# The position MLP is spread over steps 0 to 4 with tanh for SiLU, the second-half experts run in step 0, and the causal mask stands earlier on GpSimd's queue

## The chip, the cores and the metric

The kernel runs on one NeuronCore of one Trainium2 chip. The metric is device time in microseconds of one execution; smaller is better.

## The reference, cut to what matters

`x` is (2, 512, 128) and passes through four residual blocks: one mixture of experts and three attention layers.

```python
x = x + moe(x, cond)             # 8 routed experts (top 2) and a shared one, gated by leaky relu
x = x + attn1(x, fside, mask)    # layer 0 here: the (16, 512, 512) bias is an input
x = x + attn2(x, ...)            # layer 1: l2-normed q and k, bias from a position MLP
x = x + attn3(x, ...)            # layer 2: the same with its own weights

def rel_pos_bias(n, w0, b0, g0, w1, b1, g1, w2, b2, dtype):
    pos = jnp.arange(-n + 1, n, dtype=dtype)[:, None]
    h = jax.nn.silu(ln(pos @ w0 + b0, g0))
    h = jax.nn.silu(ln(h @ w1 + b1, g1))
    h = h @ w2 + b2
    idx = i[:, None] - i[None, :] + n - 1
    return jnp.transpose(h[idx], (2, 0, 1))      # (16, n, n), depends on i - j alone
```

Attention is causal, has 16 heads of 64 with one shared key and value head, and one null key and value. The output is `ln(out @ Wo, g_out)`.

## The kernel before

**Staging.** Each attention layer is eight steps (row block of 128 queries, batch), `s = 2 * block + batch`, and a step is 16 heads. The keys seen grow with the block: scores are 128 columns wide in steps 0 and 1, 256 in 2 and 3, 384 in 4 and 5, 512 in 6 and 7. Narrow steps take two heads as one lot. Each head goes TensorE `scores` (L1362), VectorE `logits` (L997, adds the bias, takes the maximum, one custom instruction), ScalarE `exponentials` (L675), TensorE `probs_transposed` (L1378), a copy on ScalarE or VectorE, TensorE `times_values` (L1388). Between the heads stand, at places given by six tables (`TENSOR_AT_NARROW` and so on), the output of the step before (`reciprocals_wide`, `normalize`, `null_weights_t`, `project_output`, `output_stats`, `add_output`) and the input of the next (`input_t`, `project_kvn`, `project_q`, `raw_queries`, `split_keys`, `keys_t`, `queries_t`). Each engine has its own in-order program, written out by hand; semaphores tie them together. A step `(layer, s)` with `s` of 8 or 9 in the code is step 0 or 1 of the next layer.

**GpSimd (POOL)**, per step (L537): second half of `spread_reciprocals` of the step before, `queries` for the next step, `output_rstd`, `input_rstd`, the causal mask `causal(t)` in steps 1, 3 and 5 (it masks the diagonal block of the bias for the block of rows that starts with the next step), `spread_reciprocals`, four `queries_ones`, and in steps 0 and 1 `null_products`, a product over 1024 columns. TensorE's scores wait for `queries_ones`.

**The preamble** (before step 0) loads weights, computes router and experts for all 1024 tokens in two halves (`gate_up`, ScalarE `leaky`, VectorE `gate_times_up`, router, `coefficients_t`, `spread`, VectorE `times_weights`, `down`, VectorE `add_experts`), and the first layer of the position MLP: VectorE L791 makes `pos * w0 + b0`, `position_stats`, POOL `position_rstd`, ScalarE `normalize_positions` (eight activations), TensorE `positions_t`, ScalarE `position_silu` (the Silu activation), TensorE and VectorE `position_hidden`, statistics. The second layer of the MLP and its table (`position_table`) run in step 0, all three `null_outputs` too. TensorE waits for all eight `x_ready` before step 0 (L1467).

**The bias of layers 1 and 2.** `position_table` leaves a (16, 639) table per layer in `m_bias`, on 16 partitions. ScalarE's queue writes it skewed to DRAM, `spread_relative(l)` (L738): 16 heads x 128 rows of 2 KB. Layer 1's goes at the end of step 1, layer 2's at the end of step 3. SyncE's queue reads it back (L406), after every table has been written, at the end of step 5 for layer 1 and of step 7 for layer 2; VectorE waits for it at head 0 of the layer (L1005).

```python
            def relative_bias(l):
                sp.wait_ge(rel_bias_out, 32)
                sp.dma_start(bias[:, l], rel_bias[l].rearrange("h p c -> p h c")).then_inc(bias_in[l], 16)
```

## Time and profile before

| | |
|---|---|
| median of 3 runs | 698.44 us (694.92 to 704.04) |
| the profiled execution | 690.07 us |
| its span, first to last instruction | 688.3 us |
| mean granted TensorE clock | 0.979 |
| TensorE, VectorE, ScalarE, POOL busy | 620.7, 518.7, 466.3, 314.9 us |

Engines run in parallel, so the busy times do not add up. Matmuls are pipelined, and a busy TensorE is not one at its peak. The clock is a share of 2.4 GHz, 0.5 being 1.2 GHz.

### The profile page before, as it was taken

The page shows a single profiled execution, that of the slowest core. Times are in us where ns is not written, and L with a number is a line of the kernel's source. Part 1 is how long each engine was busy: PE and PEld are TensorE (multiplying, and loading weights), DVE is VectorE, ACT ScalarE, POOL GpSimd, SP SyncE. Part 2 cuts the span into 40 slices and gives each one's busy share as a digit, 9 for nine tenths or more (in the row PEclk, how much of TensorE's full clock was granted, in tenths as well). Part 3 has the DMA queues.
Part 4 walks back from the last instruction along what each step waited for, and adds up shares of the span by engine and source line. Part 5 has one row for each costly group of instructions (what it writes and reads, how often), then busy time and mean ns, then how long its engine had stood idle before and what let it go on. Part 6 is the DMA issues. An engine that isn't in the chain of part 4 may idle for free.

```text
span 688.3 us, 13788 instructions
## 1 busy us (share of the span) xinstructions
PE 620.7 (90%) x4190; PEld 463.0 (67%) x4190; DVE 518.7 (75%) x1767; ACT 466.3 (68%) x1321; POOL 314.9 (46%) x372
## 2 busy tenths in 40 slices
PE   7987966998999999889889999999888989999996
PEld 3556644776776777657667777777655766777774
DVE  3763568777767768788898887877888888787763
ACT  2535544677777787677668668787667867868762
POOL 4232245335324244675666355453766465456200
PEclk9999987999999999999999999999999999999999
DMA  6800406986984100600000000000000000000000
GB/s 164 251 5 1 123 0 160 173 98 178 199 116 179 67 0 5 242 1 1 1 1 1 1 1 1 2 1 2 1 1 6 5 4 2 4 6 2 5 1 8
DMA packets 26920, 34.82 MB, mean 51 GB/s; under 512 B 4816, under 2 KB 15440, under 8 KB 26848
## 3 DMA queue, kind: packets, MB, share of 16 engines
q1 hardware_dynamic: 21424, 25.01, 11.2%
q10 hardware_dynamic: 5424, 8.93, 10.2%
q8 instruction: 35, 0.57, 0.3%
q14 instruction: 37, 0.30, 0.1%
HBM read 25.03 MB, written 8.91 MB: 49 GB/s over the span
## 4 chain that ended last, share of the span: by engine, by line
PE 62%; DVE 15%; issue 11%; ACT 9%; POOL 1%; DMA 1%; ACTq 1%; DVEq 0%; POOLq 0%
PE bank L1200 49%; PE bank L1384 10%; ACT probs L681 3%; DVE probs L1014 3%; PE bank L1426 1%; ACT q_n L653 1%; ACT probs_t L695 1%; DVE o_t L1051 1%; DVE k_split L970 1%; ACT o_t L672 1%; ACT bias L604 1%; DMA m_b<-in_b_t 1%; DVE xn L936 1%; DVE values L960 1%; ACT q_stack L664 1%
## 5 line engine op out<-in xcount | busy, mean ns | idle before, releaser
L681 ACT ACTIVATE probs<-probs,neg_max 128x128 f32<-128x128 f32 (+3 forms) x384 | 215.2, 563 | 84.1 <-DVE neg_max L1014 82.8
L1014 DVE CUSTOM_DVE_ANT_0 probs<-bank,bias,neg_null 128x128 f32<-128x128 f32 (+3 forms) x384 | 202.5, 547 | 91.6 <-PE bank L1200 86.6
L1200 PE MATMUL bank<-keys,q_stack 128*128 128x128 f32 (+3 forms) x384 | 155.6, 417 | 11.6 <-issue 10.4
L695 ACT COPY probs_t<-bank 128x512 f32<-128x512 f32 (+2 forms) x216 | 110.9, 515 | 75.7 <-PE bank L1384 75.2
L1384 PE MATMUL bank<-ident,probs 128*128 128x128 f32 x960 | 153.6, 275 | 1.3 <-ACT probs_t L695 0.9
L1200 PE MATMUL bank<-probs_t,values 128*64 128x256 f32 x960 | 125.5, 391 | 12.2 <-DVE o_t L1051 9.0
L1384 PEld LDWEIGHTS bank<-ident,probs 128*128 128x128 f32 x960 | 116.9, 140 | 18.9 <-issue 1.7
L1200 PE MATMUL bank<-keys,q_ones 128*128 128x128 f32 (+3 forms) x384 | 120.3, 325 | 0.0
L1200 PEld LDWEIGHTS bank<-keys,q_stack 128*128 128x128 f32 x384 | 74.5, 194 | 40.5 <-issue 37.0
L1200 PEld LDWEIGHTS bank<-probs_t,values 128*64 128x64 f32 x960 | 61.3, 137 | 49.5 <-issue 20.4
L1200 PEld LDWEIGHTS bank<-keys,q_ones 128*128 128x128 f32 x384 | 74.3, 193 | 11.3 <-issue 11.3
L681 ACT ACTIVATION_READ_ACCUMULATOR probs<-probs,neg_max 128x1 f32 x384 | 74.2, 193 | 0.0
L519 POOL CAST q_ones<-q_stack 64x512 fp32r<-64x512 f32 x96 | 56.0, 611 | 37.8 <-ACT q_stack L664 37.8
L487 POOL TENSOR_TENSOR y_rstd<-y_var,rsqrt_power 128x1 f32<-128x1 f32 x24 | 14.2, 593 | 128.1 <-DVE y_var L1063 128.1
L497 POOL TENSOR_TENSOR r_norm<-sumsq,norm_power 128x9 f32<-128x9 f32 (+1 forms) x32 | 55.2, 1725 | 29.4 <-DVE sumsq L953 28.9
L526 POOL COPY r_b<-r_denom 128x512 f32<-128x512 f32 x48 | 29.4, 612 | 84.3 <-DVE null_w L1043 84.3
L1200 PE MATMUL bank<-ident_r,q_split 128*128 128x128 f32 x384 | 54.8, 280 | 4.6 <-ACT q_stack L664 3.4
L1200 PEld LDWEIGHTS bank<-ident_r,q_split 128*128 128x128 f32 x384 | 47.7, 191 | 11.5 <-issue 11.5
L1200 PE MATMUL bank<-w_o,o_t 128*128 128x128 f32 x384 | 49.6, 284 | 5.0 <-DVE null_wt L1055 4.7
L664 ACT CAST q_stack<-bank 128x512 fp32r<-128x512 f32 x96 | 51.1, 582 | 4.3 <-PE bank L1200 4.1
L1200 PE MATMUL bank<-w_q,xn_t 128*128 128x512 f32 x96 | 52.4, 628 | 0.1
L1200 PEld LDWEIGHTS bank<-w_o,o_t 128*128 128x128 f32 x384 | 45.8, 196 | 9.2 <-DVE o_t L1051 5.5
(153 smaller groups left out, 903.7 us busy)
## 6 DMA issues: line engine op xcount, KB each, us to landing
rel_bias<-m_bias ACTq DMA_DIRECT2D x2, 4096.0 KB, 46.2
bias<-rel_bias SPq DMA_DIRECT2D x2, 4096.0 KB, 14.1
bias<-in_attn_bias SPq DMA_DIRECT2D x1, 4096.0 KB, 35.0
bias<-in_attn_bias SPq DMA_DIRECT2D x1, 3072.0 KB, 29.9
bias<-in_attn_bias SPq DMA_DIRECT2D x1, 2048.0 KB, 9.6
bias<-in_attn_bias SPq DMA_DIRECT2D x1, 1024.0 KB, 11.3
w_q<-in_w_q SPq DMA_DIRECT2D x1, 1024.0 KB, 5.5
x_res<-in_x SPq DMA_DIRECT2D x2, 256.0 KB, 5.7
```

Source lines behind the costliest of these rows:

```text
L487: pool.tensor_tensor(y_rstd[:], y_var[:], rsqrt_power[:, 0:1], ALU.pow).then_inc(y_rstd_ready, 1)
L497: pool.tensor_tensor(r_norm[:, a:b], sumsq[:, a:b], power, ALU.pow).then_inc(norm_ready, 1)
L519: pool.tensor_copy(q_ones[0:DH, b, hs, :], q_stack[0:DH, b, hs, :]).then_inc(q_ones_ready, 1)
L526: pool.tensor_copy(r_b[:, hs, :], r_denom[:, hs].unsqueeze(2).to_broadcast([P, HALF, DH])).then_inc(r_spread, 1)
L604: act.activation(m_h[:, i, :], m_h[:, i, :], ACT.Identity, bias=m_shift[:, i:i + 1], scale=m_rstd[:, i:i + 1]).then_inc(m_norm_ready, 1)
L653: act.activation(squares, misc[half][:], ACT.Square).then_inc(q_sq_sb, 1)
L664: act.copy(q_stack[:, b, hs, :].rearrange("p h c -> p (h c)"), misc[g % 2][:]).then_inc(q_ready, 1)
L681: act.activation(probs[:, i % RING, cols], probs[:, i % RING, cols], ACT.Exp, bias=neg_max[:, s % BATCH, h:h + 1], scale=-1.0, accum_out=s ...
L695: act.copy(probs_t[:, i % T_RING, 0:n * w], probs_t_bank[i % 2][:, 0:n * w]).then_inc(copied_scalar, 1)
L1014: dve.tensor_tensor_reduce(probs[:, i % RING, cols], scores_ps[i % 2][:, cols], part[:, h, :], -1.0, neg_null[:, s % BATCH, h:h + 1], ALU. ...
L1200: return pe.matmul(to, stationary, moving, start=start, stop=stop, skip_group_check=True)
L1384: ins = pe.transpose(probs_t_bank[i % 2][:, P * c:P * (c + 1)], probs[:, i % RING, P * c:P * (c + 1)], ident[:])
```

## The change

- The preamble keeps only the experts of tokens 0 to 511 to the end. The `spread`, `times_weights`, `down` and `add_experts` of the second half run in step 0 (heads 0 to 13, with PSUM banks 4 and 5); TensorE starts step 0 at four `x_ready`.
- The position MLP leaves the preamble. Step 0: `position_inputs` and `position_stats` on VectorE, normalisation on POOL (eight instructions). Step 1: transposes, tanh, silu. Step 2: `position_hidden`, statistics. Step 3: normalisation on ScalarE (heads 5 and 6), transposes, tanh, silu. Step 4: both tables, and at its end both `spread_relative`. All of it shares PSUM bank 5, which `times_values` uses too and waits for.
- SiLU is `u * (tanh(u) + 1)` with the factors 0.5 folded into `m_cols`, `m_w1` and `m_w2`: tanh on ScalarE, one VectorE instruction behind it.
- `null_outputs` 1 and 2 move to steps 5 and 6, `null_products` 1 and 2 to steps 4 and 5, `null_key` to step 1, `null_table` to steps 5 and 6. In step 0 of layer 0 `queries_ones` runs on VectorE.
- `causal` stands ahead of `output_rstd` and `input_rstd`.
- Small loads for the router move from SyncE's queue to ScalarE's, those of `w0`, `b0`, `b1` the other way; `attention_bias(1)` no longer waits for the tables. Warming products are 4 and 1, not 3.

```diff
@@ SyncE
             sp.wait_ge(x_ready, STEPS)
-            sp.wait_ge(m_out_sb, 2)
             attention_bias(1)
@@ POOL
+            def normalize_positions():
+                pool.wait_ge(m_rstd_ready, 1)
+                for i in range(STEPS):
+                    pool.tensor_scalar(m_h[:, i, :], m_h[:, i, :], m_mv[:, i, 0:1], m_rstd[:, i:i + 1],
+                                       ALU.subtract, ALU.mult).then_inc(m_norm_ready, 1)
...
+                if layer == 0 and s == 3:
+                    position_rstd(1)
                 if m.exists():
                     for half in range(2):
                         queries(m, half)
+                if layer == 0 and s == 0:
+                    position_rstd(0)
+                    normalize_positions()
+                if layer == 0 and s == 5:
+                    null_products(2)
+                if layer == 0 and s % 2 == 1 and s // 2 + 1 < ROWS:
+                    causal(s // 2 + 1)
                 if s >= 1:
                     output_rstd(Step(layer, s - 1))
                 if after.exists():
                     input_rstd(after)
-                if layer == 0 and s % 2 == 1 and s // 2 + 1 < ROWS:
-                    causal(s // 2 + 1)
                 spread_reciprocals(Step(layer, s), 0)
...
-                if layer == 0 and s < LAYERS - 1:
-                    null_products(s + 1)
+                if layer == 0 and s == 4:
+                    null_products(1)
@@ ScalarE
+            def position_tanh(stage, l):
 
                 act.wait_ge(m_t_ps, 2 * stage + l + 1)
+                act.wait_ge(m_scaled, 1)
+                act.activation(m_h[:, ROWS * l:ROWS * (l + 1), :].rearrange("p s c -> p (s c)"), bank[5][:], ACT.Tanh,
+                               scale=m_cols[:, 2 * stage + l:2 * stage + l + 1]).then_inc(m_tanh, 1)
...
-                    elif h == 1:
-                        normalize_positions(1)
-                    elif h == 4:
-                        for l in range(2):
-                            position_silu(1, l)
+                    if layer == 0 and s in (1, 3) and h in (10, 13):
+                        position_tanh(s // 2, (h - 10) // 3)
+                    if layer == 0 and s == 3 and h in (5, 6):
+                        normalize_positions(h - 5)
...
-            act.wait_ge(m_out_sb, 2)
-            spread_relative(0)
             for layer in range(LAYERS - 1):
                 for s in range(BEFORE_LOOP, BEFORE_LOOP + STEPS):
                     step(layer, s)
-                    if (layer, s) == (0, 3):
-                        spread_relative(1)
+                    if (layer, s) == (0, 4):
+                        act.wait_ge(m_out_sb, 2)
+                        for l in range(2):
+                            spread_relative(l)
@@ VectorE
+            def position_silu(stage, l):
+                dve.wait_ge(m_tanh, 2 * stage + l + 1)
+                to = m_h[:, ROWS * l:ROWS * (l + 1), :].rearrange("p s c -> p (s c)")
+                dve.scalar_tensor_tensor(out=to, in0=to, scalar=1.0, in1=bank[5][:],
+                                         op0=ALU.add, op1=ALU.mult).then_inc(m_t_sb, 1)
...
                     if layer == 0 and s == 0:
-                        if h == 0:
-                            position_shift(1)
-                        if h == 7:
-                            for l in range(2):
-                                position_table(l)
-                        if h == 9:
+                        if h == 6:
+                            position_inputs()
+                        if h == 8:
+                            position_stats()
+                        if h in (1, 2, 4, 5):
+                            times_weights(PAIRS + (1, 2, 4, 5).index(h))
+                        if h == 10:
+                            null_outputs(0)
+                        if h == 12:
                             null_squares()
-                        if h == 15:
-                            for l in range(1, LAYERS):
-                                null_key(l)
...
+                    if layer == 0 and s == 1 and h == 6:
+                        for l in range(1, LAYERS):
+                            null_key(l)
+                    if layer == 0 and h in (11, 14):
+                        if s in (1, 3):
+                            position_silu(s // 2, (h - 11) // 3)
+                        if s == 2:
+                            position_hidden((h - 11) // 3)
+                        if s == 4:
+                            position_table((h - 11) // 3)
+                    if layer == 0 and s == 2 and h == 15:
+                        dve.wait_ge(m_h_sb, 2)
+                        position_stats()
+                    if layer == 0 and s == 3 and h == 4:
+                        position_shift()
@@ TensorE
+                if layer == 0 and g == GROUPS // 2 and s < 7:
+                    signal, n_lent = ((x_ready, STEPS), (m_t_sb, 2), (m_h_sb, 2), (m_t_sb, 4), (m_out_sb, 2),
+                                      (null_out_sb, 2), (null_out_sb, 3))[s]
+                    pe.wait_ge(signal, n_lent)
...
-                        if h in (7, 8, 9):
-                            null_outputs(h - 7)
+                        if layer == 0 and h in (0, 1, 3, 4):
+                            spread(PAIRS + (0, 1, 3, 4).index(h))
+                        if layer == 0 and h == 7:
+                            null_outputs(0)
+                        if layer == 0 and h in (8, 9, 10, 11):
+                            down(STEPS // 2 + h - 8)
...
+                    if layer == 0 and h in (9, 12):
+                        if s in (1, 3):
+                            positions_t(s // 2, (h - 9) // 3)
+                        if s == 2:
+                            position_hidden((h - 9) // 3)
+                        if s == 4:
+                            position_table((h - 9) // 3)
+                    if layer == 0 and s in (5, 6) and h == 9:
+                        null_outputs(s - 4)
```

## Rows read from the trace of the kernel before

**Rows 1.** The page, part 4: the chain that ended last, by engine.
```profile
PE 62%; DVE 15%; issue 11%; ACT 9%; POOL 1%; DMA 1%; ACTq 1%; DVEq 0%; POOLq 0%
```

**Rows 2.** Busy by stage: stage, us, PE, PEld, DVE, ACT, POOL, PEclk, DMA, GB/s.
```profile
0.00:59.34 59.34, 51.39 (x227) 32.57 (x227) 33.84 (x122) 20.35 (x36) 20.13 (x23) 0.94 0.46 122
59.34:89.55 30.21, 21.64 (x149) 14.91 (x147) 15.05 (x62) 18.55 (x58) 10.50 (x13) 1.00 0.24 71
89.55:115.76 26.21, 19.51 (x116) 14.20 (x116) 19.71 (x65) 13.27 (x49) 12.64 (x14) 0.83 0.25 75
115.76:139.29 23.53, 19.93 (x127) 15.45 (x127) 17.46 (x65) 15.32 (x48) 7.32 (x11) 0.84 1.02 168
139.29:162.67 23.38, 19.83 (x148) 15.52 (x146) 18.43 (x63) 16.51 (x50) 10.62 (x14) 1.00 0.68 93
162.67:187.32 24.65, 24.32 (x172) 18.96 (x170) 18.41 (x65) 18.28 (x52) 8.11 (x12) 1.00 1.02 220
187.32:214.31 26.99, 25.69 (x181) 19.86 (x180) 19.65 (x65) 19.54 (x56) 10.38 (x13) 1.00 0.63 88
...
243.26:273.80 30.54, 30.54 (x219) 23.19 (x218) 23.31 (x72) 22.88 (x56) 14.03 (x16) 1.00 0.00 1
...
498.94:519.85 20.91, 16.81 (x118) 12.41 (x116) 18.83 (x72) 14.10 (x52) 13.94 (x17) 1.00 0.00 1
519.85:541.89 22.04, 19.19 (x138) 14.78 (x134) 19.43 (x71) 16.33 (x51) 13.31 (x16) 1.00 0.02 4
```

**Rows 3.** Timeline of the preamble, ScalarE, then VectorE: start, length, instruction, idle before.
```profile
17.23 3.19 ACT L604 ACTIVATE bias<-bias,m_shift,m_rstd 128x128 f32<-128x128 f32 x8 [0.29 <-DVE m_shift L785]
...
21.10 1.28 ACT L612 ACT_TABLE_LOAD   x1
...
10.33 2.19 DVE L791 SCALAR_TENSOR_TENSOR bias<-bias,pos 128x128 f32<-128x128 f32 x8 [8.94 <-DMA m_b<-in_b_t]
...
32.98 1.28 DVE L879 TENSOR_TENSOR bias<-bank,bias 128x512 f32<-128x512 f32 x2
```

**Rows 4.** Timeline at the ends of steps 0, 1 and 3: TensorE, VectorE, POOL.
```profile
91.21 0.85 PE L1200 MATMUL bank<-w_kvn,xn_t 128*128 128x144 f32 x2 [4.53 <-ACT xn_t L641]
...
111.80 0.36 PE L1200 MATMUL bank<-keys,q_stack 128*128 128x256 f32 x1 [2.78 <-issue]
...
161.84 0.41 PE L1200 MATMUL bank<-keys,q_stack 128*128 128x384 f32 x1 [2.38 <-issue]
...
87.27 2.35 DVE L895 SCALAR_TENSOR_TENSOR null_kl<-null_k,null_r,k_factor 128x64 f32<-128x64 f32 x1 [0.22 <-POOL null_r L466]
...
111.09 4.75 DVE L1070 SCALAR_TENSOR_TENSOR x_res<-y_c,y_rstd,x_res 128x128 f32<-128x128 f32 x1
...
108.58 2.02 POOL L533 TENSOR_SCALAR_AFFINE_SELECT bias<-bias 128x2048 f32<-128x2048 f32 x1
...
113.35 2.34 POOL L477 TENSOR_TENSOR q_n<-w_q,null_kl 128x1024 f32<-128x1024 f32 x1
```

**Rows 5.** Timeline of TensorE: one spread, part of one down, two tables, null output.
```profile
29.51 0.73 PE L1200 MATMUL bank<-q_stack 16*128 16x512 f32 x2
...
56.16 0.83 PE L1200 MATMUL bank<-bias,probs_t 128*128 128x128 f32 x6
...
68.53 1.89 PE L1200 MATMUL bank<-bias,m_w 128*16 128x512 f32 x4 [1.74 <-ACT bias L612]
70.26 1.91 PE L1200 MATMUL bank<-w_o,null_v_cols 128*16 128x128 f32 x16
```

**Rows 6.** The DMA view: the issues of the rel_bias table.
```profile
rel_bias<-m_bias ACTq DMA_DIRECT2D x2, 4096.0 KB, 46.2
bias<-rel_bias SPq DMA_DIRECT2D x2, 4096.0 KB, 14.1
```

**Rows 7.** Busy time while one table's write moves alone, columns of rows 2.
```profile
140.00:154.00 14.00, 12.83 (x96) 9.81 (x92) 10.41 (x39) 10.62 (x35) 4.77 (x6) 1.00 0.92 100
```

More of the change, by code:

```diff
@@ L564, in _ @@
             input_rstd(Step(None, 1))
-            for g in range(GROUPS):
-                queries_ones(Step(None, 0), g)
-            position_rstd(1)
             for s in range(BEFORE_LOOP):
@@ L704, in _ @@
             raw_queries(first, 1)
-            for j in range(CHUNKS + 2, 2 * CHUNKS):
-                leaky(j)
-            for g in range(GROUPS):
+            for g in range(2):
                 queries_t(first, g)
+            leaky(CHUNKS + 2)
+            for g in range(2, GROUPS):
+                queries_t(first, g)
+            leaky(CHUNKS + 3)
+            leaky(CHUNKS + 4)
             def step(layer, s):
@@ L1212, in _ @@
                     ins.then_inc(x_t_ps, 1)
+            for _ in range(WARM[1]):
+                mm(bank[6][:], warm[:, 0:P], warm)
             def router():
```

261 lines of the change are left out of this document (128 added, 133 removed).

## Prediction, made before the changed kernel was run

> **What bounds the kernel now.** I read the chain of waits first: TensorE holds 62% of it [rows 1]. Then I cut the span at the first logits instruction of each step and asked for the busy time of each engine by stage [rows 2]. The reader is to see three zones. Up to 59.34 us there are no logits at all. In steps 0 to 3 of the first layer TensorE is busy for only 21.64, 19.51, 19.93 and 19.83 us of 30.21, 26.21, 23.53 and 23.38, and its granted clock is 0.83 and 0.84 in two of them (part of the stretch at 1.2 instead of 2.4 GHz). From step 4 on TensorE is nearly full (24.32 of 24.65, 30.54 of 30.54 in step 7): there each microsecond of new TensorE work is a microsecond of time. The same steps of the last layer, where nothing but attention runs, take 20.91 (step 1) and 22.04 (step 2), though they also normalise queries. Last I read the timelines of the front [rows 3, 4] and the DMA views [rows 6, 7].
>
> The span is 688.3 us, the profiled execution 690.07, the median of the runs shown 698.44. I sum against 690.07 and scale at the end.
>
> **The preamble: -6.0.** In front of the router's exponential ScalarE runs eight normalisations (3.19 us), and in front of the later leaky activations a table load of 1.28 [rows 3]. Both leave, the small loads that the router waits for come first on ScalarE's queue, and an extra warming product covers TensorE's idle stretch ahead of the gate products. I take 1.7 for these on the router's chain. Two additions of position_hidden (together 1.28 on VectorE [rows 3]) leave the path to the first xn: 3.0 in all. Behind xn, four spreads (0.73 each) and four downs (about 1.2 each: six of its ten instructions take 0.83) leave TensorE, 7.7 [rows 5]. The handshakes from ScalarE to VectorE for gate and up stay, so I count 3.0 of the 7.7. Bounds: -3.0 (none of the 7.7) and -10.7 (all).
>
> **Step 0: -6.2.**
> (a) null_key leaves head 15. VectorE stood there for POOL's null lengths, then 2.35 us in one instruction on 64 columns while POOL's null_products ran; TensorE then idles 4.53 [rows 4]. With the 0.8 from scores to logits that is 5.3.
> (b) On TensorE the tables (1.89), eight transposes (1.1) and two of three null outputs (1.9 each) leave, 6.8; spreads and downs come, 7.7 [rows 5]: +0.9.
> (c) ScalarE's second normalisations and its table loads leave. Of the step's 8.57 us of idle TensorE 4.0 are not (a); I take 2.8 of them for these.
> (d) VectorE gets four products (0.65 each), the position inputs (2.19 and the scalings, 3.3), the statistics (eight more over 128 columns, 2.5 with the aggregation) and an addition of 0.65 [rows 3]: from 15.05 busy to about 24, nearly the bound: +1.0.
> (e) POOL's eight normalisations: null_products does 1024 columns in 2.34 [rows 4], so 128 are 0.3 and eight 2.4, or 5 with a high fixed cost. Behind them wait input_rstd and the queries_ones of step 1. They begin after the statistics at head 8 and end before input_rstd's input comes at head 13: nothing.
> Bounds: -2 and -9.
>
> **Step 1: -4.4.** VectorE's last addition takes 4.75 us, while POOL runs the late causal mask (2.02), four copies and null_products (2.34) one behind another; TensorE waits 2.78 for the ones behind the mask [rows 4]. All this leaves. The same step of the last layer (20.91), less 0.9 for query normalisation, is 20.0; eight transposes (1.1) and 0.7 of waiting make 21.8 of 26.21. For a tanh or a silu I take 0.65, VectorE's row of that size [rows 3]; ScalarE is idle for half the step, and that hides them.
>
> **Step 2: +0.3.** 22.04 less 1.0 is 21.0 [rows 2]; eight products of position_hidden (sixteen instructions) add 2.1, and position_stats at head 15 (2.5 on VectorE ahead of the next logits, most of it in VectorE's slack) 0.7: 23.8.
>
> **Step 3: +1.5.** The mask leaves: -2.4 [rows 4]. Transposes add 1.1. Two blocks of four normalisations (1.6 each, half of 3.19 [rows 3]) stand on ScalarE in front of the second raw_queries and of reciprocals_wide; VectorE's normalize and TensorE's times_values wait behind them: 2.8, bounds 0 and 3.2.
>
> **Step 4: +2.2.** Two tables on a full TensorE, 1.9 [rows 5], and 0.3 for the hand-over. Sum to the end of step 4: -6.0 - 6.2 - 4.4 + 0.3 + 1.5 + 2.2 = **-12.6**.
>
> **Steps 5 to 7** last 273.80 - 187.32 = 86.5 now. Step 5 loses its mask (1.0 of the 1.3 that TensorE idles) and gains a null output (1.91), step 6 gains one: 89.3 [rows 2, 5]. null_products (2.34) lies in POOL's idle time there.
>
> **What the change queues up.** Before, the two position tables left for DRAM at the ends of steps 1 and 3, some 47 us apart, and each took 46.2 us from issue to landing [rows 6]. From 140 to 154 us only one of them was moving, at 100 GB/s and with the DMA engines at a share of 0.92 [rows 7]. Now both are issued at the end of step 4. 8.39 MB at 100 GB/s are 83.9 us, and 4.3 for start and landing (46.2 less 41.9) make 88.2. SyncE waits for both (rel_bias_out at 32) before it loads layer 1's bias, 14.1 us [rows 6]. So that bias is there 0.3 + 88.2 + 14.1 = 102.6 us after step 5's start, and layer 1's first logits want it after 89.3. **The stall is 13.3 us.** What hid the transfer was about 65 us of attention (from 162.7 + 46.2 to 273.8); that cover is gone. While VectorE waits at head 0, TensorE can run two lots ahead (-1), and its clock, low in the steps with idle stretches of 4.53 and 2.78, falls again (+2). Since the stall shrinks by what steps 5 to 7 grow, the sum is -12.6 + (102.6 - 86.5) + 1 = **+4.5**. No row has two tables queued together. Lower bound: they fill the engines to a share of 1.0, 77 + 4.3 = 81, and the stall is 6. Upper: 2 x 46.2 = 92.4, and 17.5. I go by the measured rate.
>
> The Trainium skill (SBUF — State Buffer, "Door 1: The DMA port swizzle") says that a transfer from partitions 0 to 15 reaches 4 of 16 ports, about 109 GB/s at most, and ("Can I just issue two DMAs to hit both halves?") that two at once gained 6%. By its figures, an estimate, the tables would take 81 us and the stall be 6, where the row's rate gives 13.3.
>
> **Rivals.**
> Forecast (0.68): gains in front, bias late. 690.07 + 4.5 = 694.6; times 698.44/690.07 it is **703**. Its own range is 696 to 711.
> No stall (0.12): together the tables run as fast as the bias loads do (4 MB in 14.1 [rows 6]). Then -12.6 + 0.9 + 1.9 = -9.8: scaled, 689. Against it stands that one alone ran at 100 GB/s with the engines 0.92 busy [rows 7].
> Larger front gains (0.08): all of the 7.7 leaves the preamble and step 0 reaches -9: about -20, then +16.1 and +1: 696.
> Slower (0.12): the relay TensorE, ScalarE, VectorE, TensorE at heads 9 to 14, twice in each of steps 1 to 4. I let its waits hide behind other lots. If each of the eight held TensorE for 1.7 us more (a tanh and a silu at 0.65 with hand-overs), that is +13.6 on +4.5, scaled 717. From 1.2 us each it decides. Speaking for it: in step 4 TensorE idles only 0.3, so nothing there absorbs a wait. That tanh forces table loads is a variant: 4 x 2 x 1.28 = 10.2 us on ScalarE.
>
> The Trainium skill (ScalarE: Activation LUTs, "Table sets: the hidden batching unit") puts tanh in exp's set, by which no table would be loaded; no row here has a tanh.
>
> **Chances.** 2% is about what a measurement of this kernel can tell from no change; that is below 684.5 and above 712.4. Faster needs both no stall and larger gains: 0.05. Slower is the relay case less its mild end: 0.11. The rest, 0.84, is within 2%. The range takes in the case without a stall and stops short of the full relay case: 688 to 713.
>
> **What would show it.** First logits near 53 us, step 0 about 24, step 1 about 22, steps 2 and 3 near 24 and 25, step 4 near 27. Both writes of rel_bias issued near 175, the second landing 88 us later; the load of the bias issued then, not at step 5's end; VectorE idle for 10 to 18 us before layer 1's first logits, released by that load. No table load at a tanh. I am wrong if the pair lands in 50 us, or if steps 1 to 4 exceed these lengths by more than 2 us each.

## The result, and the profile after

The changed kernel takes **721.30 us** (median of 4 runs, 716.85 to 723.62) against 697.20 (694.92 to 704.04) before: a ratio of 1.036 [1.032, 1.041]. That is slower, outside the forecast's range of 688 to 713. The profiled execution took 722.5 us with a span of 720.7, 32.4 more than the 688.3 of before. Ratios compare only those executions of a kernel that fall into its faster state, while medians take in all of them, so that a ratio can differ from the quotient of two medians (e9 below: 708.16 us, ratio 1.006).

Busy time of the changed kernel by stage, cut as in [rows 2] at the first logits of each step (preamble, steps 0 to 7, then step 1 of layer 1):

```profile
0.00:54.07 54.07, 44.94 (x160) 25.13 (x160) 24.51 (x74) 13.20 (x23) 14.64 (x17) 0.91 0.50 134
54.07:83.11 29.04, 25.26 (x141) 18.12 (x142) 21.40 (x92) 12.22 (x46) 15.09 (x20) 0.78 0.17 43
83.11:107.61 24.50, 20.81 (x126) 16.11 (x126) 16.68 (x69) 14.34 (x51) 10.50 (x14) 0.85 0.15 45
107.61:133.00 25.39, 22.85 (x171) 18.05 (x171) 19.14 (x83) 16.53 (x51) 9.36 (x14) 1.00 0.33 118
133.00:160.47 27.47, 22.25 (x139) 17.61 (x141) 18.23 (x68) 18.73 (x57) 10.82 (x12) 0.88 0.01 1
160.47:186.91 26.44, 26.43 (x177) 19.35 (x178) 19.63 (x69) 18.92 (x53) 8.48 (x12) 1.00 0.43 159
186.91:230.03 43.12, 29.26 (x196) 22.28 (x192) 20.00 (x69) 20.00 (x58) 15.10 (x15) 0.84 0.88 97
230.03:269.06 39.03, 33.64 (x219) 25.23 (x218) 22.05 (x68) 22.50 (x57) 8.53 (x12) 0.91 0.91 100
269.06:299.31 30.25, 30.25 (x216) 22.92 (x215) 23.36 (x73) 22.91 (x56) 14.01 (x16) 1.00 0.51 153
...
322.42:347.70 25.28, 22.79 (x116) 18.00 (x112) 17.16 (x71) 14.02 (x51) 14.41 (x17) 0.71 0.01 2
```

The reader is to see three things. The front gained almost nothing: step 5 starts at 186.91, where it started at 187.32 before. Steps 5 and 6, the ones under the table writes (DMA share 0.88 and 0.91), take 43.12 and 39.03 us instead of 26.99 and 28.95; steps 5 to 7 together 112.40 instead of 86.48, **25.9 more**. And in steps 1 to 3 of layer 1, where the change does nothing, 6.4 us come from a lower granted clock (0.71 in step 1, 0.92 before).

What fills step 5, in its timeline (ScalarE's queue, ScalarE, TensorE):

```profile
186.72 0.67 ACTq L751 DMA_DIRECT2D rel_bias<-m_bias  x1
187.43 14.88 ACTq L751 DMA_DIRECT2D rel_bias<-m_bias  x1
202.40 0.48 ACT L704 COPY probs_t<-bank 128x384 f32<-128x384 f32 x1 [14.18 <-issue]
203.03 0.45 PE L1432 MATMUL bank<-ident,probs 128*128 128x128 f32 x1 [13.51 <-ACT probs_t L704]
```

The first write's issue took 0.67 us, the second's **14.88**. ScalarE runs its program in order, so nothing behind that issue started: ScalarE idles 14.18 us and TensorE 13.51 for the copy of `probs_t`. In step 6 TensorE stops again, in the middle of a group of equal products and for no releaser:

```profile
253.62 0.86 PE L1246 MATMUL bank<-probs_t,values 128*64 128x256 f32 x5
259.87 2.40 PE L1246 MATMUL bank<-probs_t,values 128*64 128x256 f32 x10 [5.39 <-issue]
```

The DMA view of 252 to 260 us shows what was moving, and of the issues the tables' landing:

```profile
q10 hardware_dynamic: 387, 0.79, 88.8%
q8 instruction: 1, 0.02, 0.7%
q14 instruction: 1, 0.01, 0.2%
...
rel_bias<-m_bias ACTq DMA_DIRECT2D x2, 4096.0 KB, 65.5
bias<-rel_bias SPq DMA_DIRECT2D x2, 4096.0 KB, 13.8
```

The last line has the median of two loads; layer 1's took 13.6 us. In the window, each instruction queue moved one block, at 257.3 (16 KB) and 258.5 us, inside the idle stretch, between 387 packets of the table. The block before on the first of these queues came at 231.1, 26 us earlier. I read the gap as TensorE out of instructions, because their block came late. That is inferred from the timing, not seen: the profiles of the changed kernel and its variants have 16 such stretches above 2 us under a table's write, and each ended 2.2 to 2.7 us after a 16 KB block had begun to move.

Two places of the front. POOL and TensorE in step 0; then VectorE and TensorE at the border of steps 2 and 3:

```profile
71.70 1.66 POOL L464 TENSOR_TENSOR m_rstd<-m_var,rsqrt_power 128x8 f32<-128x8 f32 x1 [6.64 <-DVE m_var L790]
73.46 6.23 POOL L469 TENSOR_SCALAR q_n<-q_n,m_mv,m_rstd 128x128 f32<-128x128 f32 x8
79.66 0.56 POOL L460 TENSOR_TENSOR rstd<-var_eps,rsqrt_power 128x1 f32<-128x1 f32 x1
...
81.44 0.45 PE L1246 MATMUL bank<-keys,q_stack 128*128 128x128 f32 x1 [3.73 <-issue]
...
130.30 1.64 DVE L785 BATCH_NORM_STATS2 m_stats<-q_n 128x6 f32<-128x128 f32 x8
131.97 0.64 DVE L788 BATCH_NORM_AGGREGATE m_mv<-m_stats 128x2 f32<-128x6 f32 x8
...
135.01 0.85 PE L1246 MATMUL bank<-w_kvn,xn_t 128*128 128x144 f32 x2 [2.14 <-ACT xn_t L650]
```

### The profile page after: what moved, and what is told of

It reads as the page before. It is cut to its first block, busy times and chain, and to the rows that moved or that the text cites. A ratio compares the mean times of both kernels' runs of the same rounds, so it can differ in the third digit from the quotient of the medians.

```text
span 720.7 us, 13809 instructions
## 1 busy us (share of the span) xinstructions
PE 643.2 (89%) x4194; PEld 479.4 (67%) x4194; DVE 515.5 (72%) x1778; ACT 458.2 (64%) x1308; POOL 319.3 (44%) x376
## 4 chain that ended last, share of the span: by engine, by line
PE 63%; issue 13%; DVE 12%; ACT 7%; POOL 0%; ACTq 0%; DVEq 0%; POOLq 0%
PE bank L1246 50%; PE bank L1432 11%; ACT probs L690 3%; DVE probs L1048 2%; PE bank L1478 1%; ACT q_n L662 1%; DVE k_split L1004 1%; DVE values L994 1%; DVE o_t L1085 1%; ACT o_t L681 1%; ACT probs_t L704 1%; DVE neg_max L1048 1%; DVE k_n L997 1%; ACT q_stack L673 0%; DVE probs_t L1057 0%
## 5 line engine op out<-in xcount | busy, mean ns | idle before, releaser
L1432 PE MATMUL bank<-ident,probs 128*128 128x128 f32 x960 | 157.2, 279 | 15.0 <-ACT probs_t L704 14.7
L1246 PE MATMUL bank<-keys,q_stack 128*128 128x128 f32 (+3 forms) x384 | 159.9, 427 | 8.4 <-issue 8.0
L1246 PE MATMUL bank<-probs_t,values 128*64 128x256 f32 x960 | 127.7, 395 | 17.6 <-DVE o_t L1085 10.3
L1432 PEld LDWEIGHTS bank<-ident,probs 128*128 128x128 f32 x960 | 119.1, 143 | 33.0 <-issue 15.9
L1246 PE MATMUL bank<-keys,q_ones 128*128 128x128 f32 (+3 forms) x384 | 123.8, 333 | 0.0
L1246 PEld LDWEIGHTS bank<-keys,q_stack 128*128 128x128 f32 x384 | 77.2, 201 | 40.3 <-issue 35.6
L1246 PEld LDWEIGHTS bank<-keys,q_ones 128*128 128x128 f32 x384 | 77.2, 201 | 11.4 <-issue 11.4
L1246 PE MATMUL bank<-ident_r,q_split 128*128 128x128 f32 x384 | 57.4, 288 | 4.2 <-ACT q_stack L673 1.9
L1246 PE MATMUL bank<-w_o,o_t 128*128 128x128 f32 x384 | 53.0, 297 | 4.2 <-DVE null_wt L1089 4.2
L1246 PEld LDWEIGHTS bank<-w_o,o_t 128*128 128x128 f32 x384 | 50.1, 211 | 7.1 <-DVE o_t L1085 4.0
L1057 DVE COPY probs_t<-bank 128x512 f32<-128x512 f32 (+2 forms) x72 | 42.8, 594 | 15.4 <-PE bank L1432 15.4
## 6 DMA issues: line engine op xcount, KB each, us to landing
bias<-in_attn_bias SPq DMA_DIRECT2D x1, 1024.0 KB, 13.3
```

The costliest lines, as they stand in the source:

```text
L1057: dve.tensor_copy(probs_t[:, i % T_RING, 0:n * w], probs_t_bank[i % 2][:, 0:n * w]).then_inc(copied_vector, 1)
L1246: return pe.matmul(to, stationary, moving, start=start, stop=stop, skip_group_check=True)
L1432: ins = pe.transpose(probs_t_bank[i % 2][:, P * c:P * (c + 1)], probs[:, i % RING, P * c:P * (c + 1)], ident[:])
```

## The experiments

Times are medians of 2 (e13 to e15) to 12 executions, ratios to the kernel before on the same chip with their 95% interval. "Steps 5 to 7" is from the first logits of step 5 to those of layer 1, in the profiled execution.

| kernel | us | ratio | steps 5 to 7 |
|---|---|---|---|
| changed | 721.30 | 1.036 [1.032, 1.041] | 112.4 |
| e1 writes two steps apart | 701.98 | 1.011 [0.996, 1.027] | 95.9 |
| e2 before, both writes at end of step 3 | 718.79 | 1.034 [1.018, 1.050] | 88.1 (step 4: 45.4) |
| e3 both writes on SyncE | 709.99 | 1.024 [1.019, 1.029] | 105.2 |
| e16 one write on each queue | 714.39 | 1.028 [1.016, 1.039] | 105.6 |
| e15 pair 6 us apart | 711.38 | 1.025 [1.013, 1.036] | 110.3 |
| e14 pair in halves | 734.10 | 1.057 [1.043, 1.072] | 126.1 |
| e13 pair in quarters | 743.98 | 1.070 [1.058, 1.082] | 138.2 |
| e10 second a step later, one semaphore | 709.07 | 1.017 [1.010, 1.025] | 106.9 |
| e9 the same, two semaphores | 708.16 | 1.006 [0.998, 1.014] | 99.5 |
| e7 second in layer 1 | 699.15 | 1.005 [1.000, 1.009] | 93.9 |
| e4 normalisations late | 718.57 | 1.028 [0.998, 1.058] | 113.1 |
| e8 = e7 and e4 | 693.57 | 0.993 [0.988, 0.999] | 93.7 |
| e11 = e8 in spaced quarters | 691.25 | 0.996 [0.992, 0.999] | 88.7 |
| e12 = e11, statistics spread | 689.04 | 0.990 [0.985, 0.995] | 88.8 |
| e6 before, mask moved up | 690.93 | 0.994 [0.989, 0.999] | 85.3 |

### Is it the pair of writes?

**e1**, the writes two steps apart:

```diff
                     if (layer, s) == (0, 4):
                         act.wait_ge(m_out_sb, 2)
-                        for l in range(2):
-                            spread_relative(l)
+                        spread_relative(0)
+                    if (layer, s) == (0, 6):
+                        spread_relative(1)
```

(and a semaphore for each table.)

> The changed kernel with the two writes of the rel_bias table issued one at the end of step 4 and one at the end of step 6, each with its own semaphore. Theory A (two writes queued back to back: the second issue held ScalarE's queue for 14.88 us in step 5, and the 85 us of full DMA engines starved TensorE of instructions for 5.4 us in step 6): step 5 falls from 43.1 to about 28, step 6 from 39.0 to about 31, the time from 721 to 697 to 700. Rival B (the write is merely late, as the prediction had it, and a wait for layer 1's bias would take the block's place): steps 5 and 6 shorten but layer 1's first logits wait, time above 710.

Both issues took under 0.7 us, step 5 fell to 28.39 and step 6 to 30.96. By ratio the pair costs 17 us (1.036 less 1.011), give or take 11 by the two intervals; by the profiles steps 5 to 7 are 16.5 shorter. The time is above the 697 to 700 that was expected, and what is left is not only the front, since step 7 now takes 36.50 with the second write over it.

**e2**, the kernel before with both writes together:

```diff
-            act.wait_ge(m_out_sb, 2)
-            spread_relative(0)
...
                     if (layer, s) == (0, 3):
-                        spread_relative(1)
+                        act.wait_ge(m_out_sb, 2)
+                        for l in range(2):
+                            spread_relative(l)
```

> The kernel before with both table writes issued together at the end of step 3 instead of at the ends of steps 1 and 3; nothing else changes. Theory A: the second issue holds ScalarE's queue about 15 us in step 4, which grows from 24.7 to about 39, and an instruction gap of some us on TensorE may come before the writes land 86 us later; 697 becomes 712 to 718. Theory B (the block is hidden, TensorE catches up since ScalarE is not the bound): under 702.

Timelines of ScalarE's queue and of TensorE:

```profile
164.34 21.59 ACTq L741 DMA_DIRECT2D rel_bias<-m_bias  x1
...
187.63 0.85 PE L1200 MATMUL bank<-w_kvn,xn_t 128*128 128x144 f32 x2 [18.16 <-ACT xn_t L641]
```

This one edit makes the old kernel as slow as the changed one, ratio 1.034. The hold and step 4 (45.35 us, 39 expected) are longer than forecast. No stall at layer 1 is in it: the tables left a step earlier, and the bias was in 32 us before layer 1's first logits.

### What holds the issue?

**e3** issues both from SyncE, **e16** one from each queue (e16's edit):

```diff
@@ SyncE, behind attention_bias(3)
+            sp.wait_ge(m_out_sb, 2)
...
+            sp.dma_start(rel_bias[1], skewed).then_inc(rel_bias_out, 16)
@@ ScalarE
-                        for l in range(2):
-                            spread_relative(l)
+                        spread_relative(0)
```

> The changed kernel with both table writes issued by SyncE instead of ScalarE, still back to back after the tables are made in step 4. Theory A1 (the loss of step 5 is the held queue of ScalarE): step 5 is about 28 although the DMA traffic is the same; the instruction gap of about 5 us in step 6 stays, if it comes from the full DMA engines; the bias of layer 1 then lands at about 285 to 288 us, 0 to 5 us after its first logits could start; 721 becomes 704 to 708. Rival A2 (the DMA traffic itself slows ScalarE or VectorE): step 5 stays near 43.

> The changed kernel with the first table's write on ScalarE's queue and the second's on SyncE's, both when the tables are ready. If the hold belongs to a queue, both issues take 0.7 us, ScalarE isn't held and step 5 is 28 to 33 us. If it belongs to the writes (a resource that both queues share), SyncE's is held for some 15 us, where it costs nothing: nothing else waits on SyncE then. Steps 5 to 7 are those of the pair on SyncE (32.6, 36.8, 35.8) and the time is 705 to 711 either way; the issue's length tells which.

In e3 SyncE's second issue took 15.27 us, where nothing waits behind it, and step 5 fell from 43.12 to 32.58 under the same traffic: the held ScalarE is what made it long. But steps 5 to 7 gained only 7.2 us, since three stretches without instructions (2.87, 4.02 and 4.01 us) stand where the changed kernel has one, and the time is above the 704 to 708 expected. In e16 neither issue was held (timeline of the queues), and yet steps 6 and 7 are long (windows as above). The last line is the DMA view of 187 to 200.5 us, all of it SyncE's queue:

```profile
185.44 0.65 SPq L435 DMA_DIRECT2D rel_bias<-m_bias  x1
186.27 0.67 ACTq L754 DMA_DIRECT2D rel_bias<-m_bias  x1
...
186.45:213.99 27.54, 27.18 (x196) 21.15 (x192) 19.80 (x68) 19.69 (x58) 15.15 (x15) 1.00 0.89 99
213.99:254.66 40.67, 34.33 (x219) 25.65 (x218) 21.97 (x68) 22.52 (x57) 8.53 (x12) 0.92 0.91 100
254.66:292.05 37.39, 32.56 (x216) 24.46 (x215) 23.59 (x72) 23.56 (x56) 14.02 (x16) 0.91 0.75 159
...
q1 hardware_dynamic: 653, 1.34, 90.9%
```

The engine that issues is held only behind a write on its own queue. The second write itself is not free on the other queue: its first packet moved 14.7 us after its issue, 15.5 after the first issue, which is when the hold ends in the other runs. My price for e16 (705 to 711) was too low: steps 6 and 7 took 78.1 us, through two stretches without instructions (5.66 and 4.83 us) and the low clock around them.

**e13**, **e14** and **e15** ask what sets its length: the pair in eight quarters or four halves back to back, or whole with the second at head 4 of step 5.

```diff
-                            spread_relative(l)
+                            for part in range(4):
+                                spread_relative(l, part)
```

> The changed kernel, both tables at the end of step 4 as on record, but in eight issues of a quarter each, back to back on ScalarE. If an issue is held until the queue has room for its packets (4,096 in all, of which some 680 had moved when the second issue ended), the first six issues take 0.7 us each and the last one or two are held until about 15 us after the first. If any issue behind an unfinished one is held, the second already is. The total time stays at 716 to 724 us either way.

> The changed kernel, both tables at the end of step 4, in four issues of half a table each, back to back on ScalarE. If two issues always go and the third is held for as long as it takes to prepare the first, the second takes 0.7 us, the third some 9 to 10 (4.8 for a quarter), the fourth as much or more, up to 22 when the transfer's own rate sets in: about 30 us of held queue in all, between the 15 of two whole tables and the 46 of eight quarters, and a time near 735. If the hold goes by the amount queued alone, it is 15 us in all and the time stays at 721.

> The changed kernel with the second table's write issued at head 4 of step 5 instead of right behind the first, some 7 us later. If the hold lasts until a fixed point after the first issue (15.6 us in the changed kernel), the second issue takes 8 to 9 us and the time falls by about 6, to 713 to 716. If the hold is the second write's own preparation while another moves, it takes 15 us again (and the issue 28 us behind it would have been held too, which it was not).

Timelines of ScalarE's queue: e13's third, sixth and eighth issue, e14's third and fourth, e15's second:

```profile
187.58 4.78 ACTq L753 DMA_DIRECT2D rel_bias<-m_bias  x1
...
202.06 11.26 ACTq L753 DMA_DIRECT2D rel_bias<-m_bias  x1
...
223.94 10.30 ACTq L753 DMA_DIRECT2D rel_bias<-m_bias  x1
```

```profile
189.29 14.19 ACTq L753 DMA_DIRECT2D rel_bias<-m_bias  x1
203.51 20.11 ACTq L753 DMA_DIRECT2D rel_bias<-m_bias  x1
```

```profile
188.76 9.58 ACTq L753 DMA_DIRECT2D rel_bias<-m_bias  x1
```

Put each issue's end against the first issue's start and what was queued ahead of it. One whole table ahead: 15.6 us (changed), 15.6 (e14, third), 15.6 (e15), 15.8 (e13, fifth), 15.9 (e3), 16.0 (e4). One and a quarter: 27.1. One and a half: 35.8 and, in e13, 37.7. One and three quarters: 48.0. Beyond one table each quarter more costs 10 to 11 us, which is what a quarter takes to move: the 4,128 packets of the pair moved in 85.2 us, 48.4 per us, and 512 of them in 10.6. So these issues were let go when what was ahead had drained to a rest: with one table ahead 690 of 2,048 packets had moved in the changed kernel, and 1,358 were still to go; over all these issues it is 1,315 to 1,411. That is why quarters made it worse and not better (their last issue has more ahead), and why e9's second issue, 28 us behind the first, was free (0.60 us). The idea on record for e13, that the queue has room for some 3,400 packets, is refuted, and with it the 716 to 724 us expected. e14's forecast of about 735 us was met, but not its reason: the third issue took 14.19 us and not 9 to 10. e15's hold, 9.58 us, is near the 8 to 9 forecast for a fixed end, and its time a little below the 713 to 716.

This rest of some 1,350 packets describes these issues and is no mechanism, and three issues do not fit it. e13's third and fourth were held 4.78 us each and let go with 785 and 1,067 packets ahead, where half a table ahead was free in e14. In e2 the hold lasted 22.3 us, to a rest of 1,138; there the first write's packets began only 4.5 us after its issue, against 1.3. And since e16's second write also began to move only at 15.5 us, on a queue of its own, the first 15.6 us may be the preparation of the first write as well as a full queue; for the later pieces only the draining fits. No run here separates the two.

The Trainium skill (DMA: Bandwidth & Descriptors, "Issuing engines are not separate DMA queues") says that issuing from several engines saves only the sequencer's time for the issue, usually small beside the transfer. The runs agree on the transfer (from the first issue to the last landing 87.0 us in the changed kernel, 86.9 in e16) but show that this time can be 14.9 us, and TensorE's as well.

### The stall on record, and the traffic

**e9** and **e10** issue the second write at the end of step 5; e10 keeps the single semaphore.

```diff
-                        for l in range(2):
-                            spread_relative(l)
+                        spread_relative(0)
+                    if (layer, s) == (0, 5):
+                        spread_relative(1)
```

> The changed kernel with the second write at the end of step 5, one step behind the first. The theory on record (a stall at layer 1's first logits, because the pair lands late) and the theory of the held queue part here. If the second issue is held only because the first write's descriptors still fill the queue, it is issued in 0.7 us now, step 5 is 28 to 29 us, the pair still lands 86 to 88 us behind the first issue, and layer 1's bias comes some 103 us after step 5's start: layer 1 waits for it by as much as steps 5 to 7 are shorter than that (13 us at their forecast length, 5 or less if the traffic makes them 98 or more). If a second issue is held whenever another write is in flight, ScalarE stands about 15 us in step 6 instead of step 5 and the time stays near 715 to 721.

> The changed kernel with one edit: the second table's write goes out at the end of step 5 instead of right behind the first. Both still count on one semaphore, so layer 1's bias waits for the pair, as on record. The second issue was free at this distance (0.66 us), so steps 5 and 6 have no held queue. The pair moves one behind the other and lands 86 us after the first issue, the bias some 101 us after it. The stall on record is then real and only hidden in the changed kernel: layer 1's first logits wait for the bias by 101 less the length of steps 5 to 7, which is 2 us if one stretch without instructions falls into them (99 with it, as in the run before), 8 to 12 us if none does. If the pair overlapped when apart, the bias comes by 85 us and nothing waits.

e9 could not show the stall, contrary to its expectation: with a semaphore per table, layer 1's bias was loaded as soon as the first had landed, at 228.3. e10 could. Its bias load was issued at 273.21 and took 14.9: in at 288.1, **102.0 us** after step 5's start (102.6 on record). Yet nothing waited for it, since steps 5 to 7 took 106.9 us, not 89.3: TensorE was idle for 3.15, 4.57 and 3.73 us with no held queue. So e10's forecast of a wait of 2 to 12 us missed too, and no run here shows the stall.

**e7** takes the second write out of the layer (edit against e1):

```diff
-                    if (layer, s) == (0, 6):
+                    if (layer, s) == (1, 4):
                         spread_relative(1)
```

> The changed kernel with the first table's write where it was (end of step 4 of layer 0) and the second table's at the end of step 4 of layer 1, each with a semaphore of its own; layer 2's bias is loaded behind it. If the writes' packets are what lengthens the steps they run in (instructions come late while they move), steps 5 and 6 stay as with the writes two steps apart (28.4 and 31.0 us), step 7 falls from 36.5 to 30.3, and a gap of TensorE with no data to wait for turns up in steps 4 to 6 of layer 1 or not at all; some 693 to 697 us in all. If step 7's length came from something else (the null outputs, the tables' own work), it stays near 36 and the time is that of the writes two steps apart, 702.

Step 7, with a write over it (e1) and without (e7), then step 5 of e7:

```profile
242.18:278.68 36.50, 32.98 (x215) 25.34 (x214) 23.08 (x72) 24.49 (x61) 14.94 (x18) 0.91 0.89 98
```

```profile
246.63:276.88 30.25, 30.25 (x216) 22.90 (x215) 23.36 (x73) 23.09 (x58) 14.04 (x16) 1.00 0.00 1
...
182.95:215.66 32.71, 29.56 (x196) 23.12 (x192) 19.97 (x68) 19.96 (x58) 15.16 (x15) 0.90 0.87 96
```

The time is 699.15 us, above the 693 to 697 expected. Step 7 lost its 6.2 us with the write. Step 5 did not stay at e1's 28.39: under the same write it has an idle stretch of 3.15 us (an instruction block came at 201.3, in it) that e1's execution did not have. The two kernels are the same up to there, so whether a write starves TensorE in a given place changes from one execution to the next. No such stretch shows in layer 1 under the second write, nor in steps 2 to 5 of the kernel before under its two. e2's pair ran over steps 4 to 6 with one of 1.66 us, in step 5, which ended 2.4 us after a 16 KB block.

**e4** is told below. **e8** (e7 and e4 together) and **e11**, in quarters one every eight heads (the first quarter stays at the end of step 4):

```diff
+                    if layer < 2 and s in (5, 6) and h in (0, 8) and (s, h) != (5, 0):
+                        spread_relative(layer, (s - 5) * 2 + h // 8)
```

> As e7, and the eight normalisations of the position rows on GpSimd (with the power ahead of them) go behind the null lengths of step 0. If the two causes add up: step 0 at 23 to 24 us instead of 29, steps 5 to 7 of layer 0 near 28.4, 31 and 30.3, and 687 to 692 us in all, level with or below the kernel before. If step 0's gain is given back later, as it was with the normalisations alone moved (718.6 against 721), it is 693 to 697.

> The writes in layers 0 and 1 and the normalisations late, as in the 693.6 us kernel, but each table is written in four quarters of its rows, at the end of step 4 and at heads 8, 0 and 8 of steps 5 and 6. If TensorE runs out of instructions because their packets wait behind 46 us of queued table packets, a quarter leaves room every 14 us: no stretch above 2 us without work in steps 5 and 6, step 5 at 28.4 us, and 3 to 5 us less than the kernel with whole writes (689 to 691). If it is the rate of the write and not its queue, the gap and the time stay (693.6).

e8 is the first version below the kernel before, by 0.7%, at 693.57 where 687 to 692 was expected: step 5 held a starved stretch again (2.33 us, 32.47 in all). e11's steps 5 to 7:

```profile
178.57:206.11 27.54, 27.18 (x196) 21.15 (x192) 19.80 (x69) 19.70 (x58) 15.13 (x15) 1.00 0.69 78
206.11:237.05 30.94, 30.94 (x219) 23.48 (x218) 22.25 (x67) 22.36 (x57) 8.50 (x12) 1.00 0.71 98
237.05:267.30 30.25, 30.25 (x216) 22.91 (x215) 23.35 (x73) 23.08 (x58) 14.02 (x16) 1.00 0.30 111
```

TensorE is full in all three and the sum is 88.7 us, the length this work has by itself. The 16 KB blocks of these steps came 12 to 16 us apart (190.4, 202.7, 218.6, 232.2), not 26 to 29, and each began to move 0.5 to 0.8 us before a quarter landed (191.0, 203.5, 219.2, 232.7), as if it had waited for the queued packets. That a gain follows is not shown: the times of e8 and e11 don't differ beyond their intervals (3 to 5 us were expected), and a write of a whole table also left step 5 without a stretch in e1 and e9. The case for quarters rests on these rows and the same ones in e12.

### The front

**e4**, the position normalisations at the end of POOL's step 0:

```diff
-                if layer == 0 and s == 0:
-                    position_rstd(0)
-                    normalize_positions()
...
                     null_lengths()
+                    position_rstd(0)
+                    normalize_positions()
```

> The changed kernel with POOL's position_rstd and its eight normalisations moved behind null_lengths at the end of step 0's list, so that input_rstd, the spread reciprocals and queries_ones of step 1 go first. Theory (POOL's normalisations, 6.2 us and not 2.4, hold step 1's ones and the xn of step 2, and TensorE idles 3.7 us): first logits of step 1 about 4 us sooner, step 0 from 29.0 to about 25, the total 3 to 5 us less than the changed kernel: 717. Rival (step 0 is long because VectorE's position inputs and statistics stand in the logits' way and because of the low clock): within 1 us of 721.

Its step 0, and step 1 of layer 2:

```profile
54.05:76.92 22.87, 19.98 (x141) 15.31 (x142) 19.76 (x91) 12.12 (x45) 6.43 (x9) 1.00 0.10 28
...
518.80:546.57 27.77, 25.70 (x117) 19.89 (x116) 17.15 (x71) 14.45 (x51) 14.36 (x17) 0.62 0.01 3
```

And TensorE in its step 1:

```profile
87.25 0.66 PE L1477 MATMUL bank<-ident,r_b 128*128 128x128 f32 x4 [2.73 <-POOL r_b L536]
```

Step 0 fell from 29.04 to 22.87. Not all of that is the edit, since the clock was 1.00 and not 0.78: e8 and e12, with the same edit, have 25.97 and 25.96 at 0.80, and e1, without it, 26.55 at 0.93. So the edit gives 3.1 us at a low clock (29.04 against 25.96) and at most 3.7 near full clock (26.55 against 22.87), about the 3.73 that TensorE idled. Late, they stand in front of POOL's `r_b` instead, for which TensorE now idles 2.73 us in step 1 (25.38 long). The median fell only by 2.7, with an interval of the ratio of 3% to either side, so the time shows nothing: in this execution step 1 of layer 2 took 27.77 instead of 20.91 [rows 2], at a clock of 0.62, with nothing of the change in it.

**e12** spreads the second `position_stats` over heads 0 to 2 of step 3:

```diff
-                    if layer == 0 and s == 2 and h == 15:
+                    if layer == 0 and s == 3 and h in (0, 1):
                         dve.wait_ge(m_h_sb, 2)
-                        position_stats()
+                        some_stats(h)
+                    if layer == 0 and s == 3 and h == 2:
+                        position_aggregates()
```

> As with the quarters, and the second position statistics (eight over 128 columns and eight aggregations, 2.2 us) leave head 15 of step 2 and stand at heads 0, 1 and 2 of step 3. TensorE's 2.14 us of idle time at step 3's start, which ends with ScalarE's xn_t, goes if these statistics were what held VectorE back; steps 2 and 3 together shorten from 51.4 to 53 down to some 49 to 50, and the time by 2 to 4 us against the quarters. If VectorE is merely late by the same work a few heads further on, the two steps keep their sum.

```profile
104.34:127.30 22.96, 20.54 (x154) 16.57 (x154) 16.76 (x66) 15.19 (x49) 8.19 (x12) 1.00 0.34 124
127.30:156.65 29.35, 25.02 (x158) 19.47 (x156) 20.60 (x84) 20.23 (x60) 11.94 (x14) 0.83 0.02 4
```

Against e11 step 2 gains 2.4 us and step 3 gives 1.8 back: 52.3 against 53.0, with TensorE idle 2.11 us a little later, for `q_raw`. The delay moved, as the rival had it. At 689.04 us and a ratio of 0.990 it has the lowest time of all, but its interval overlaps those of e8, e11 and e6.

**e6** is one part of the change alone on the kernel before, the mask moved up:

```diff
+                if layer == 0 and s % 2 == 1 and s // 2 + 1 < ROWS:
+                    causal(s // 2 + 1)
                 if s >= 1:
                     output_rstd(Step(layer, s - 1))
```

> The kernel before with one part of the change: the late causal mask on GpSimd moves ahead of the output's and input's reciprocal roots. By the prediction's steps: TensorE's idle stretches of 2.78, 2.38 and about 1 us at the ends of steps 1, 3 and 5 go, steps 1 and 3 shorten by some 2.5 each and step 5 by 1, about -6 us on the kernel before. If the mask only changes places with what it delayed (queries or reciprocals wait for it instead), the steps stay and the time is the same within 2 us.

Its steps 1, 2, 3 and 5, and step 1 of the last layer:

```profile
90.53:114.46 23.93, 18.87 (x107) 14.26 (x109) 16.08 (x66) 12.89 (x48) 9.70 (x12) 0.79 0.05 13
114.46:135.38 20.92, 18.84 (x138) 14.82 (x138) 17.86 (x65) 15.69 (x49) 10.29 (x14) 1.00 1.03 214
135.38:157.72 22.34, 20.23 (x148) 15.62 (x146) 17.49 (x64) 16.03 (x50) 10.27 (x13) 1.00 0.94 115
182.37:208.17 25.80, 25.47 (x181) 19.79 (x180) 18.42 (x66) 19.58 (x58) 10.49 (x13) 1.00 0.76 117
```

```profile
492.90:518.19 25.29, 22.80 (x116) 18.00 (x112) 17.18 (x72) 14.04 (x51) 14.42 (x17) 0.70 0.01 4
```

TensorE at the start of step 2, in the kernel before and in e6:

```profile
117.78 0.84 PE L1200 MATMUL bank<-w_kvn,xn_t 128*128 128x144 f32 x2 [2.77 <-ACT xn_t L641]
...
116.49 0.51 PE L1200 MATMUL bank<-w_kvn,xn_t 128*128 128x144 f32 x2 [0.52 <-ACT xn_t L641]
```

Against [rows 2] the steps give 2.3, 2.6, 1.0 and 1.2 us. The wait of step 3 is gone and that of step 1 is 0.81 instead of 2.78, but step 3 is shorter by only 1.0. The 2.6 of step 2, which was not forecast, is in the main a wait that went, 2.77 down to 0.52, beside the clock (0.84 before, 1.00 now). The median falls by 6.3, but by the ratio it is 4 us, and its interval goes from 1 to 7.5. So the mask was a real cost of the kernel before, of about the size forecast in all, but not step by step.

## Why the prediction was wrong

**The step that failed** is the one in "What the change queues up": "VectorE waits at head 0" of layer 1 and "The stall is 13.3 us". Its inputs were right. The pair moved one after the other at 97 to 100 GB/s, from the first issue to the second landing 87.0 us (88.2 on record), and the bias was in 100.5 us after step 5's start (102.6): the load issued at 273.80, 13.6 more, less 186.91. The Trainium skill's figure for 16 partitions, from which 81 us followed (SBUF — State Buffer, "Door 1: The DMA port swizzle"), was the more distant of the two. Wrong was that steps 5 to 7 take 89.3 us while the pair moves. I asked only who waits for the data, and not who waits behind the issue, and had put both issues on ScalarE at nothing. With the hold (14.88 us, TensorE 13.51), one starved stretch (5.39) and the clock at 0.84 and 0.91, these steps took 112.4, and the bias was there 11.9 us before anyone wanted it. I said it would be wrong if "the pair lands in 50 us" or steps 1 to 4 run over by more than 2 us each (steps 1 and 3 did, by 2.5); the part that broke had no such sign. Against the 88.7 of e11, the 23.7 us are: hold 13.5, starved 5.4, and the rest, 4.8, put down to the lower clock and restarts. These are shares of one profile and not what each would give back alone: without the hold, in e3, steps 5 to 7 still took 105.2. And no run shows the stall itself.

**Preamble**: -6.0 on record, -5.3 measured (54.07). It scatters between 50.8 and 54.7 us in the runs with this front, and between 59.3 and 63.6 in those with the old one. No ScalarE table load stands at a tanh, and a tanh takes 0.67 to 0.69 us (0.65 on record).

**Step 0**: -6.2 on record (24.0), -1.2 measured (29.04). The term that failed is (e). The eight normalisations took 6.23 us, 0.78 each, not 2.4 in all and above my bound of 5; scaling 2.34 us for 1024 columns down to 128 left out a cost per instruction. They began at 73.46, not in time for what is behind them: `input_rstd` at 79.66 and the copies for the scores, where TensorE idles 3.73. With them out of the way step 0 takes 22.87 at a clock of 1.00 (e4) and 25.96 at 0.80 (e12), 1.1 under and 2.0 over the forecast. So (e) is 3 to 4 of the missing 5.0 us and the clock the rest, and (a) to (d) together hold only at full clock.

**Step 1**: 21.8 on record, 24.50 measured, at a clock of 0.85. I had taken the last layer's step at full clock. The mask's wait is gone, as forecast and, to 0.81 us, in e6; no run here brought this step below 23.4.

**Step 2**: 23.8 on record, 25.39 measured. The products fit (22.96 in e12, where the statistics are gone, 23.1 forecast without them); the statistics at head 15 (1.64 and 0.64 us) delay the next logits by their whole length, not by 0.7. **Step 3**: 24.9 against 27.47: TensorE idles 2.14 at its start for the same statistics, at a clock of 0.88. e12 shows the two as one debt. **Step 4**: 26.9 against 26.44.

Front in all: -12.6 on record, -0.4 measured. Of the missing 12.2 us, 5.0 are step 0 and 6.9 steps 1 to 3; the preamble and step 4 nearly cancel.

**Clock**: I gave it 2 us. Layer 1 alone lost 6.4 in steps 1 to 3. That is not the change's: before's own executions reach from 690.8 us at a mean clock of 0.98 to 706.2 at 0.94, and e4 and e6 have such a loss in layer 2 (9.6 and 7.1 us in its steps 1 to 3, against the same steps of the kernel before), the latter with nothing of the change but the mask. [rows 2] come from one with little of it, so the two profiles differ by 32.4 us where the medians differ by 24.1.

**Rivals**: the relay of tanh and silu (717) came nearest in number, by luck: 13.6 us of waits were assumed, and the longest waits of TensorE in front of the position products are 0.80, 0.72 and 1.06 us in steps 1, 2 and 3, each time for VectorE's `o_t`, and step 4 took less than forecast. No stall at layer 1 was right for the wrong reason, and its time, 689, is what e12 takes, where nothing is held and no such stretch shows. The upper end of the forecast's own range, 711, does not follow from its bound: a stall of 17.5 gives 707.

## What to carry to other kernels

Cost an issue as well as a transfer: what stands behind a DMA instruction on its engine waits when most of a large write is still queued ahead of it on that queue (14.9 us behind one of 2,048 packets, no wait once 704 were left), and if that engine feeds TensorE, TensorE waits too. Put large writes on a queue with nothing behind them, or issue pieces at the pace at which they drain, not back to back. And when a transfer's cover is counted in steps, count those steps as they run beside that transfer, not as they ran alone.

## What had not been expected of the hardware

- An issuing engine is held by what is queued on its own queue alone: 14.88 us behind one table of 2,048 packets of 2 KB, 0.67 on the other queue at the same moment, though the packets of that second write began to move only 14.7 us later. Back-to-back pieces hold longer (46 us in all for eight quarters).
- During a write of 44 to 87 us that keeps the DMA engines 0.9 busy TensorE stops for 2.3 to 5.7 us at a time, each time with an instruction block moving inside the gap: in all ten kernels that write a whole table, or two, over steps 5 to 7 (the changed one and e1, e3, e4, e7 to e10, e15, e16). Spaced quarters of one table had none in two kernels, one profile each, nor had e13 and e14 once their hold was over. The Trainium skill (Runtime: NRT & Kernel Launch, "Instruction fetch mechanics") says that refilling a 16 KB block is mostly hidden; outside such writes the rows agree, inside them, as I read the gaps, they don't. What delays the block, and why layer 1 and the steps of before were spared, was not taken apart.
- POOL's instruction on 128 columns (a subtraction and a product in one) costs 0.78 us, a third of the 2.34 of its product on 1024.
